# Listing live edges by the partition that owns them: one matmul in place of 80, placed one group earlier

## The chip, the cores and the metric

The kernel runs on one NeuronCore of a Trainium2 chip. The metric is device time in microseconds (us), the median of three runs. Engines are named as in the profile: PE (TensorE, with its weight loads as PEld), DVE (VectorE), ACT (ScalarE), POOL (GpSimd) and SP (SyncE, which issues most loads).

## What is computed

The layer is a graph attention with a residual and a layer norm, over N = 4096 nodes of H = 512 features and 8 heads. A 0/1 adjacency matrix says which scores count; 10000 given pairs (sub, obj) overwrite scores.

```python
att = ((q * k).sum(-1) / np.sqrt(DK)).T            # per pair and head
scores = jnp.zeros((HEADS, n, n)).at[:, sub, obj].set(att)
scores = jnp.where(mask[None], -jnp.inf, scores)   # mask: adjacency is 0
scores = scores.at[:, di, di].set(1e-07)
attn = jax.nn.softmax(scores, axis=2)
x = _layernorm(x + (attn.sum(axis=0) / HEADS) @ inst_feature)
```

A pair changes the result only where the adjacency holds a one off the diagonal; such a pair is called a live edge. With these inputs there are few: they fit into one tile of 128.

## The kernel before

The rows are worked in 8 groups of 512 (4 banks of 128 rows). A group goes through the 32 tiles of x in 8 chunks of 4. For a chunk, SP loads 1 MB of the adjacency; DVE marks the ones (`find_edges`, L579), adds the marks up for the neighbour counts (`add_edges`, L596, L603); ACT scales the marks by a power of two into the selection (L1084); PE multiplies the selection with the high and the low half of x (L1284, L1285), so 32 matmuls of 512 columns for a chunk. Two buffers hold marks and four hold selections, so DVE and ACT work some chunks ahead of PE. Groups 0 and 1 run together; the others follow one by one.

When PE has finished a group, ACT reads its banks (L1122) and scales the group's own rows (L1132, `own_parts`) during chunk 1 of the next; DVE mixes the rows in chunk 2 (`mix_rows`, L515, L518) and ACT finishes and sends them in chunk 3. The order on each engine is written out by hand; it is the order of issue, and each engine takes its own stream in order.

Edges are handled beside this. 125 partitions hold 80 pairs each (ET = 80). POOL gathers the adjacency value of all pairs, 80 gathers into `adj_val` (L400). In group 3 (SLOT_GROUP), behind chunk 2, DVE waits for them and counts (`edge_counts`, L653 to L659); PE makes each partition's base, the number of live edges in the partitions before it, with two small matmuls behind its own chunk 2 (`edge_bases`, L1309, L1310). Behind chunk 7 DVE computes the slot of every live edge (`edge_slots`, L664 to L677) and loads the number of tiles into a register. In group 4, behind chunk 1, DVE makes the list (`edge_list`, L681 to L714): it splits the two ends of each pair into two digits of 6 bits, then, for each tile, compares the 80 slots of a partition with the 128 lanes (`chosen`, L696, 125 x 80 x 128 results); PE, behind chunk 0 of group 4, loads the number of tiles (L1388) and brings the digits to their lanes with 80 matmuls of 4 columns (L1316); DVE puts the digits together (L702 to L706). Then it announces the list (`listed`, L714), for which POOL waits with its gathers of the ends' rows (L404) and SP with the weights, in front of the loads of group 5 (L358). Scores are computed in group 5, and the rest follows up to group 7, whose rows end the run; in the tail DVE waits for PE's banks and for rows that come back from DRAM (L526, L527).

## Time and profile before

| | us |
|---|---|
| median of three runs | 475.12 (474.96 to 475.25) |
| profiled execution | 475.02 |
| its span, first to last instruction | 473.3 |
| PE busy | 462.4 |
| DVE busy | 310.1 |
| ACT busy | 244.2 |
| POOL busy | 135.3 |

The profile is of one execution; all its times are from the start of the span. In a timeline a row gives the start, the duration, the engine, the line of the kernel and the tiles written and read; brackets give how long the engine had been idle and what released it. A busy PE is modelled at the end of each matmul: matmuls overlap, so that starts, not durations, tell its pace.

### The profile page before, as it was taken

The numbers are of one execution on the slowest core, as the hardware profiler recorded it, in microseconds if no ns is written. First come the engines' busy times: TensorE is split into PE (matmuls) and PEld (weight loads), VectorE is DVE, ScalarE is ACT, GpSimd is POOL, SyncE is SP. The second block draws the span as 40 slices with busy tenths as digits, with TensorE's granted clock in tenths as the row PEclk, the third lists the DMA queues.
The fourth block names the chain that finished last, engine by engine and source line by source line (L and its number), as shares of the span: only waits on it lengthen the run. The fifth ranks groups of instructions, "written<-read, shape, count | busy, mean of one in ns | idle before, by whom it ended". The sixth has DMA issues, their size and how long they took to land.

```text
span 473.3 us, 6231 instructions
## 1 busy us (share of the span) xinstructions
PE 462.4 (98%) x2234; PEld 212.6 (45%) x2234; DVE 310.1 (66%) x560; ACT 244.2 (52%) x390; POOL 135.3 (29%) x114
## 2 busy tenths in 40 slices
PE   8999999999999999999999999999999999999994
PEld 3344444444444444444454444444454444444441
DVE  6889999952947725747577437741559570795565
ACT  2453777724694932952328427840428580665302
POOL 1003888887888875000020000000002000010012
PEclk9999999999999999999999999999999999999998
DMA  8969999573494984882229957960407691672345
GB/s 277 352 230 420 355 352 332 188 246 106 133 380 136 367 293 119 291 332 89 90 97 332 388 249 271 347 271 1 158 21 245 252 372 62 238 244 77 89 114 155
DMA packets 32721, 107.35 MB, mean 227 GB/s; under 512 B 4850, under 2 KB 4975, under 8 KB 24754
## 3 DMA queue, kind: packets, MB, share of 16 engines
q1 hardware_dynamic: 20338, 86.87, 50.1%
q10 hardware_dynamic: 8912, 17.57, 10.3%
q0 software_dynamic: 3440, 2.51, 3.8%
q8 instruction: 18, 0.29, 0.2%
q14 instruction: 13, 0.11, 0.1%
HBM read 90.05 MB, written 17.30 MB: 227 GB/s over the span
## 4 chain that ended last, share of the span: by engine, by line
PE 85%; DVE 6%; DMA 3%; ACT 2%; issue 2%; SPq 1%; DVEq 0%
PE ps_g L1284 32%; PE ps_g L1285 32%; PE ps_g L1205 6%; PE ps_a L1205 3%; DMA adj_raw<-adj_t 3%; PE ps_a L1335 2%; PE ps_g L1302 1%; PE ps_b L1205 1%; PE ps_cnt L1205 1%; PE ps_g L1301 1%; DVE x_lo L611 1%; ACT sel L1084 1%; DVE row_max L618 1%; SPq L341 1%; ACT x_hi L1063 1%
## 5 line engine op out<-in xcount | busy, mean ns | idle before, releaser
L1284 PE MATMUL ps_g<-x_hi,sel 128*128 128x512 f16 x736 | 278.9, 379 | 0.7 <-ACT sel L1084 0.7
L1285 PE MATMUL ps_g<-x_lo,sel 128*128 128x512 f16 x736 | 278.9, 379 | 0.0
L1084 ACT ACTIVATE sel<-ind,down 128x512 bf16<-128x512 bf16 x246 | 155.2, 708 | 101.9 <-DVE ind L579 76.0
L400 POOL DMA_INDIRECT adj_val_space<-adj_t,adj_index_space x80 | 119.0, 1487 | 64.6 <-DVE adj_index_space L645 40.5
L1284 PEld LDWEIGHTS ps_g<-x_hi,sel 128*128 128x128 bf16 x736 | 72.1, 98 | 86.7 <-ACT sel L1084 1.2
L1285 PEld LDWEIGHTS ps_g<-x_lo,sel 128*128 128x128 bf16 x736 | 72.0, 98 | 85.7 <-issue 0.7
L579 DVE TENSOR_SCALAR ind<-adj_raw 128x2048 bf16<-128x2048 f32 x62 | 77.2, 1247 | 18.3 <-ACT sel L1084 9.6
L596 DVE TENSOR_TENSOR count<-count,ind 128x2048 bf16<-128x2048 bf16 x50 | 61.2, 1225 | 1.6
L1063 ACT ACTIVATE x_hi<-x_space,up 128x512 f16<-128x512 f32 x32 | 20.8, 712 | 39.1 <-DVE up L629 39.1
L515 DVE SCALAR_TENSOR_TENSOR y_row<-g_row,w_off,x_row 128x512 f32<-128x512 f32 x28 | 20.7, 740 | 22.3 <-ACT x_row L1132 13.9
L427 POOL COPY ends<-edge_sb 128x2 int32<-128x2 int32 x1 | 0.2, 183 | 106.1 <-DVE row_top L791 106.1
L1205 PE MATMUL ps_g<-x_lo,sel 128*128 128x512 f16 x112 | 28.7, 379 | 0.0
L1205 PE MATMUL ps_g<-x_hi,sel 128*128 128x512 f16 x112 | 26.0, 379 | 2.0 <-ACT sel L1084 1.1
L491 DVE COPY nd_row<-diag 128x4 f32<-128x4 f32 x8 | 1.6, 197 | 38.0 <-PE ps_cnt L1272 38.0
L1122 ACT ACTIVATE g_row<-ps_g 128x512 f32<-128x512 f32 x24 | 13.6, 591 | 24.3 <-PE ps_g L1285 24.0
L1132 ACT ACTIVATE x_row<-x_row,w_self 128x512 f32<-128x512 f32 x32 | 20.4, 710 | 8.8 <-DVE w_self L502 5.9
L1101 ACT ACTIVATE y_row<-y_row,shift,rstd 128x512 f32<-128x512 f32 x31 | 22.7, 801 | 0.9 <-DVE shift L557 0.9
L611 DVE SCALAR_TENSOR_TENSOR x_lo<-x_space,up,x_hi 128x512 f16<-128x512 f32 x32 | 22.1, 746 | 0.0
L618 DVE TENSOR_REDUCE row_max<-x_space 128x4 f32<-128x2048 f32 (+1 forms) x11 | 18.7, 1698 | 3.4 <-DMA x_space<-x 3.4
L518 DVE BATCH_NORM_STATS2 stats<-y_row 128x6 f32<-128x512 f32 x28 | 19.4, 694 | 1.0
L1107 ACT ACTIVATE std<-sq_sum,eps_col 128x4 f32<-128x4 f32 (+2 forms) x10 | 3.0, 297 | 31.9 <-DVE sq_sum L548 31.9
L408 POOL DMA_INDIRECT x_space<-g_table,g_ends x2 | 1.9, 948 | 59.1 <-DMA g_table<-g_row 58.8
(258 smaller groups left out, 350.4 us busy)
## 6 DMA issues: line engine op xcount, KB each, us to landing
adj_raw<-adj_t SPq DMA_DIRECT2D x62, 1024.0 KB, 7.0
x_row<-x SPq DMA_DIRECT2D x8, 1024.0 KB, 5.6
x_space<-x SPq DMA_DIRECT2D x7, 1024.0 KB, 14.3
g_table<-g_row ACTq DMA_DIRECT2D x7, 1024.0 KB, 4.7
out<-y_row ACTq DMA_DIRECT2D x7, 1024.0 KB, 10.1
adj_raw<-adj_t SPq DMA_DIRECT2D x8, 256.0 KB, 5.3
adj_val_space<-adj_t,adj_index_space POOLq DMA_INDIRECT x80, 4.9
row_table<-x_row ACTq DMA_DIRECT2D x1, 1026.0 KB, 7.8
```

The costliest lines, as they stand in the source:

```text
L400: pool.indirect_dma_start(out=adj_val[:, c:c + 1], out_offset=None, in_=adj_flat, in_offset=bass.IndirectOffsetOnAxis(ap=adj_index[:, c:c ...
L515: nc.vector.scalar_tensor_tensor(y_row[:, k], g_row[:, k], w_off[:, n:n + 1], x_row[:, k, 0:H], ALU.mult, ALU.add).then_inc(y_made, 1)
L579: nc.vector.tensor_scalar(ind[:, s % IND_BUFS], adj_raw[:, b], 1.0, None, ALU.is_equal).then_inc(ind_made, 1)
L596: nc.vector.tensor_tensor(total, total, ind[:, s % IND_BUFS], ALU.add).then_inc(ind_added, 1)
L611: nc.vector.scalar_tensor_tensor(x_lo[:, n], x_raw[:, n // TC % X_BUFS, n % TC], up[:, n:n + 1], x_hi[:, n], ALU.mult, ALU.subtract).then_ ...
L618: nc.vector.tensor_reduce(row_max[:, ts], x_raw[:, c % X_BUFS, t:t + count], AX.X, ALU.max, apply_absolute_value=True).then_inc(x_step, 1)
L1063: nc.scalar.activation(x_hi[:, n], x_raw[:, n // TC % X_BUFS, n % TC], ACT.Copy, scale=up[:, n:n + 1]).then_inc(hi_made, 1)
L1084: nc.scalar.activation(sel[:, s % SEL_BUFS, t], ind[:, s % IND_BUFS, t], ACT.Copy, scale=down[:, n:n + 1]).then_inc(sel_made, 1)
L1101: nc.scalar.activation(y_row[:, k], y_row[:, k], ACT.Identity, bias=shift[:, k:k + 1], scale=rstd[:, k:k + 1]).then_inc(out_made, 1)
L1205: last = nc.tensor.matmul(banks[g][k], sel[:, b, t, k * P:(k + 1) * P], x_part[:, n], start=start, stop=False)
L1284: nc.tensor.matmul(ps_g[k][:], w, x_hi[:, n], start=(n == 0), stop=False)
L1285: last = nc.tensor.matmul(ps_g[k][:], w, x_lo[:, n], start=False, stop=(n == NT - 1))
```

## The change

The listing goes by owner. For lane j of a tile, the owner is the partition whose live edges include the edge number j: its base is at most j, and j is below the base plus its own count. `mark_holders` compares the 128 lanes with the two bounds of each partition and makes one row of marks, 125 x 128. One matmul with this as weights brings to each lane the whole row of its owner: the four digits of its 80 pairs, the rank of each pair among the partition's live ones, and the base in two digits, 402 columns. DVE then picks, for each digit, the pair whose rank is the lane's number less the base, plus one (four instructions with a sum).

The steps are moved as well. The digits are split behind chunk 1 of group 3. The slots and the first holders are made behind chunk 5 of group 3. PE's part stands behind its chunk 3 of group 3, with a wait for the slots, a load of the number of tiles and a wait for the holders; the load in front of group 4 stays, without its wait. DVE reads the result behind chunk 7 of group 3, in front of group 4. The array of 125 x 80 x 128 results is no longer made.

```diff
@@ -108,7 +108,18 @@
+        list_table = sb("list_table", [EP, 5 * ET + 2], BF16)
+        digits = list_table[:, 0:4 * ET].rearrange("p (f t) -> p f t", t=ET)
+        rank = list_table[:, 4 * ET:5 * ET]
+        base_digits = list_table[:, 5 * ET:5 * ET + 2]
+        holder = sb("holder", [EP, P], BF16)
+        bounds = sb("bounds", [EP, 2], F32)
+        base_i = sb("base_i", [EP, 1], I32)
+        base_digits_i = sb("base_digits_i", [EP, 2], I32)
+        end_ranks = x_space[:, 0, 1, 0:ET + 2]
+        end_base = end_ranks[:, ET:ET + 2]
+        end_rank = sb("end_rank", [P, 1], F32)
+        end_mark = x_space[:, 0, 0, 0:4 * ET].rearrange("p (f t) -> p f t", t=ET)
...
@@ -663,49 +669,68 @@
             dve.wait_ge(base_made, 1)
             nc.vector.tensor_copy(base_total[:], ps_b[:, 0:2])
             dve.drain()
-            nc.vector.scalar_tensor_tensor(place[:], live_sum[:], base_total[0:EP, 0:1], live[:], ALU.add, ALU.subtract)
+            nc.vector.tensor_copy(bounds[:, 0:1], base_total[0:EP, 0:1])
+            nc.vector.tensor_tensor(bounds[:, 1:2], base_total[0:EP, 0:1], live_sum[:, ET - 1:ET], ALU.add)
+            nc.vector.tensor_copy(base_i[:], base_total[0:EP, 0:1])
             nc.vector.tensor_scalar(n_i[:], base_total[:, 1:2], float(P - 1), None, ALU.add)
             nc.vector.tensor_scalar(valid[:], seq[:], base_total[:, 1:2], None, ALU.is_lt)
+            nc.vector.scalar_tensor_tensor(rank, live_sum[:], 1.0, live[:], ALU.mult, ALU.mult)
             dve.drain()
             nc.vector.tensor_scalar(n_tiles[:], n_i[:], P.bit_length() - 1, None, ALU.logical_shift_right)
-            dve.drain()
-            nc.vector.tensor_scalar(n_tiles[:], n_tiles[:], 1.0, None, ALU.max)
-            dve.drain()
-
-            nc.vector.scalar_tensor_tensor(slot_f[:], place[:], -NONE, live[:], ALU.add, ALU.mult)
-            dve.drain()
-            nc.vector.tensor_scalar(slot_f[:], slot_f[:], NONE, None, ALU.add).then_inc(slots_made, 1)
-
-        def edge_list(dve, tiles):
+            nc.vector.tensor_scalar(base_digits_i[:, 0:1], base_i[:], P.bit_length() - 1, None, ALU.logical_shift_right)
+            nc.vector.tensor_scalar(base_digits_i[:, 1:2], base_i[:], P - 1, None, ALU.bitwise_and)
+            dve.drain()
+            nc.vector.tensor_copy(base_digits, base_digits_i[:])
+            nc.vector.tensor_scalar(n_tiles[:], n_tiles[:], 1.0, None, ALU.max).then_inc(slots_made, 1)
+            dve.drain()
+
+        def mark_holders(dve):
+
+            nc.vector.tensor_scalar(holder[:], lane[0:EP], bounds[:, 0:1], None, ALU.is_ge)
+            dve.drain()
+            nc.vector.scalar_tensor_tensor(holder[:], lane[0:EP], bounds[:, 1:2], holder[:], ALU.is_lt,
+                                           ALU.mult).then_inc(holder_made, 1)
+            dve.drain()
+            nc.vector.tensor_scalar(bounds[:], bounds[:], -float(P), None, ALU.add)
+            dve.drain()
+
+        def edge_digits(dve):
 
             s, o = pair_sb[:, :, 0], pair_sb[:, :, 1]
             for i, end in enumerate((s, o)):
 
                 nc.vector.tensor_scalar(digits_i[:, :, 2 * i], end, 6, None, ALU.logical_shift_right)
                 nc.vector.tensor_scalar(digits_i[:, :, 2 * i + 1], end, 63, None, ALU.bitwise_and)
+            dve.wait_ge(tables_made, 6)
             nc.vector.tensor_copy(lane[:], lane_i[:])
             nc.vector.memset(src_wide[:], 0.0)
             nc.vector.memset(key[:], 0.0)
             dve.drain()
-            nc.vector.tensor_copy(digits[:], digits_i[:])
-            dve.drain()
+            nc.vector.tensor_copy(digits, digits_i.rearrange("p t f -> p f t"))
+            dve.drain()
+
+        def edge_list(dve, tiles):
+
             with dve.Fori(0, tiles) as a:
 
-                nc.vector.tensor_copy(slot_16[:], slot_f[:])
-                dve.drain()
-                nc.vector.tensor_tensor(chosen, lane[0:EP].unsqueeze(1).to_broadcast([EP, ET, P]),
-                                        slot_16[:].unsqueeze(2).to_broadcast([EP, ET, P]), ALU.is_equal)
-                dve.drain()
-
-                nc.vector.tensor_scalar(slot_f[:], slot_f[:], -float(P), None, ALU.add).then_inc(chosen_made, 1)
                 dve.wait_ge(digits_out, a + 1)
-                nc.vector.tensor_copy(end_digits[:], ps_b[:, 0:4])
+                nc.vector.tensor_copy(end_ranks, ps_b[:, 4 * ET:5 * ET + 2])
+                dve.drain()
+                nc.vector.scalar_tensor_tensor(end_rank[:], end_base[:, 0:1], -float(P), seq[:, bass.ds(a, 1)],
+                                               ALU.mult, ALU.add)
+                dve.drain()
+                nc.vector.scalar_tensor_tensor(end_rank[:], end_rank[:], 1.0, end_base[:, 1:2], ALU.add, ALU.subtract)
+                dve.drain()
+                for f in range(4):
+                    nc.vector.scalar_tensor_tensor(end_mark[:, f], end_ranks[:, 0:ET], end_rank[:],
+                                                   ps_b[:, f * ET:(f + 1) * ET], ALU.is_equal, ALU.mult,
+                                                   accum_out=end_digits[:, f:f + 1])
                 dve.drain()
                 nc.vector.scalar_tensor_tensor(src[:, bass.ds(a, 1)], end_digits[:, 0:1], 64.0, end_digits[:, 1:2],
                                                ALU.mult, ALU.add)
                 nc.vector.scalar_tensor_tensor(key[:, bass.ds(a, 1)], end_digits[:, 2:3], 64.0, end_digits[:, 3:4],
                                                ALU.mult, ALU.add)
-                dve.drain()
+                mark_holders(dve)
             nc.vector.tensor_copy(edge_sb[:, :, 0], src_wide[:])
             nc.vector.tensor_copy(edge_sb[:, 0:ET, 1], key[:])
             nc.vector.memset(edge_sb[:, ET:ET + 1, 1], 0)
@@ -1034,10 +1059,15 @@
                     if c in after:
                         after[c]()
 
-            group(SLOT_GROUP, {2: lambda: edge_counts(dve)})
-            edge_slots(dve)
+            def first_holders():
+
+                edge_slots(dve)
+                mark_holders(dve)
+
+            group(SLOT_GROUP, {1: lambda: edge_digits(dve), 2: lambda: edge_counts(dve), 5: first_holders})
             tiles = dve.value_load(n_tiles[0:1, 0:1], min_val=1, max_val=ET)
-            group(SLOT_GROUP + 1, {1: lambda: edge_list(dve, tiles)})
+            edge_list(dve, tiles)
+            group(SLOT_GROUP + 1)
             group(SCORE_GROUP)
             edge_scores(dve, tiles)
             group(SCORE_GROUP + 1, {1: lambda: edge_maxima(dve, tiles),
@@ -1310,11 +1340,12 @@
                 nc.tensor.matmul(ps_b[:, 1:2], all_ones[:], live_total[:], start=True, stop=True).then_inc(base_made, 1)
 
             def edge_list():
+
+                pe.wait_ge(slots_made, 1)
+                tiles = pe.value_load(n_tiles[0:1, 0:1], min_val=1, max_val=ET)
                 with pe.Fori(0, tiles) as a:
-                    pe.wait_ge(chosen_made, a + 1)
-                    for c in range(ET):
-                        last = nc.tensor.matmul(ps_b[:, 0:4], chosen[:, c], digits[:, c], start=(c == 0), stop=(c == ET - 1))
-                    last.then_inc(digits_out, 1)
+                    pe.wait_ge(holder_made, a + 1)
+                    nc.tensor.matmul(ps_b[:, 0:5 * ET + 2], holder[:], list_table[:], start=True, stop=True).then_inc(digits_out, 1)
 
             def spread_field(column, dst):
 
@@ -1383,10 +1414,9 @@
 
             multiply_wide(pe)
             multiply_group(pe, WIDE)
-            multiply_group(pe, SLOT_GROUP, between={2: edge_bases})
-            pe.wait_ge(slots_made, 1)
+            multiply_group(pe, SLOT_GROUP, between={2: edge_bases, 3: edge_list})
             tiles = pe.value_load(n_tiles[0:1, 0:1], min_val=1, max_val=ET)
-            multiply_group(pe, SLOT_GROUP + 1, between={0: edge_list}, count_at=CH - 1)
+            multiply_group(pe, SLOT_GROUP + 1, count_at=CH - 1)
             multiply_group(pe, SCORE_GROUP, between={CH // 2: edge_products, CH - 2: edge_spread})
             multiply_group(pe, SCORE_GROUP + 1, between={1: lambda: spread_sources(0, row_field, row_spread),
                                                          2: edge_sums}, count_at=CH - 1)
```

## Rows read from the trace of the kernel before

**Rows 1.** page, section 4: shares of the chain that ended last, by engine

```profile
PE 85%; DVE 6%; DMA 3%; ACT 2%; issue 2%; SPq 1%; DVEq 0%
```

**Rows 2.** windows: busy of PE, PEld, DVE, ACT, POOL; clock, DMA share, GB/s

```profile
252.00:265.00 13.00, 12.34 (x58) 5.56 (x58) 10.35 (x10) 12.49 (x21) 0.00 (x0) 1.00 1.03 400
...
360.00:440.00 80.00, 80.00 (x385) 37.12 (x383) 50.27 (x92) 47.98 (x77) 2.14 (x3) 1.00 0.57 204
```

**Rows 3.** timeline, PE, group 3 (start, duration, line, shapes): chunk 3, then chunk 4

```profile
194.51 0.38 PE L1284 MATMUL ps_g<-x_hi,sel 128*128 128x512 f16 x1
...
201.42 0.38 PE L1284 MATMUL ps_g<-x_hi,sel 128*128 128x512 f16 x1
```

**Rows 4.** timeline, DVE, tail (in brackets: idle before, releaser)

```profile
458.47 0.75 DVE L531 SCALAR_TENSOR_TENSOR y_row<-ps_g,x_row 128x512 f32<-128x512 f32 x1 [2.71 <-DMA x_row<-row_table]
...
466.60 0.75 DVE L531 SCALAR_TENSOR_TENSOR y_row<-ps_g,x_row 128x512 f32<-128x512 f32 x1 [0.60 <-PE ps_g L1302]
```

**Rows 5.** timeline, PE, group 4: its start, and the listing behind chunk 0

```profile
229.14 0.38 PE L1284 MATMUL ps_g<-x_hi,sel 128*128 128x512 f16 x1
...
235.83 0.38 PE L1285 MATMUL ps_g<-x_lo,sel 128*128 128x512 f16 x1
236.05 2.16 PE L1316 MATMUL ps_b<-digits,x_space 125*128 125x4 bf16 x80
238.07 0.38 PE L1284 MATMUL ps_g<-x_hi,sel 128*128 128x512 f16 x1
```

**Rows 6.** timeline, PE, group 4: end of chunk 2, start of chunk 3

```profile
251.66 0.38 PE L1285 MATMUL ps_g<-x_lo,sel 128*128 128x512 f16 x1
252.71 0.39 PE L1284 MATMUL ps_g<-x_hi,sel 128*128 128x512 f16 x1 [0.66 <-ACT sel L1084]
```

**Rows 7.** timeline, DVE, group 4

```profile
220.87 10.82 DVE L696 TENSOR_TENSOR x_space<-lane,slot 125x10240 bf16<-125x10240 bf16 x1
...
238.25 0.16 DVE L702 COPY end_digits<-ps_b 128x4 f32<-128x4 f32 x1 [6.28 <-PE ps_b L1316]
...
240.26 1.16 DVE L579 TENSOR_SCALAR ind<-adj_raw 128x2048 bf16<-128x2048 f32 x1
...
248.83 1.23 DVE L579 TENSOR_SCALAR ind<-adj_raw 128x2048 bf16<-128x2048 f32 x1
```

**Rows 8.** timeline, ACT, group 4

```profile
230.45 2.56 ACT L1132 ACTIVATE x_row<-x_row,w_self 128x512 f32<-128x512 f32 x4 [0.51 <-ACT g_row L1122]
...
250.09 2.56 ACT L1084 ACTIVATE sel<-ind,down 128x512 bf16<-128x512 bf16 x4 [0.88 <-DVE ind L579]
```

**Rows 9.** timeline, DVE, group 3

```profile
176.14 0.75 DVE L515 SCALAR_TENSOR_TENSOR y_row<-g_row,w_off,x_row 128x512 f32<-128x512 f32 x1 [9.26 <-ACT x_row L1132]
...
187.63 0.24 DVE L653 SCALAR_TENSOR_TENSOR live<-adj_val_space,off_diag 125x80 f32<-125x80 f32 x1 [5.19 <-DMA adj_val_space<-adj_t,adj_index_space]
...
194.97 1.23 DVE L596 TENSOR_TENSOR count<-count,ind 128x2048 bf16<-128x2048 bf16 x1
198.40 1.23 DVE L579 TENSOR_SCALAR ind<-adj_raw 128x2048 bf16<-128x2048 f32 x1 [2.20 <-ACT sel L1084]
...
204.48 0.15 DVE L664 COPY base_total<-ps_b 128x2 f32<-128x2 f32 x1
...
206.10 0.20 DVE L677 TENSOR_SCALAR slot_f<-slot_f 125x80 f32<-125x80 f32 x1
...
215.51 0.17 DVE L491 COPY nd_row<-diag 128x4 f32<-128x4 f32 x1 [7.13 <-PE ps_cnt L1272]
```

**Rows 10.** tile view of n_tiles: duration ns min/median/max, first and last start us

```profile
L1388 PEldq TENSOR_LOAD <-n_tiles x1: 486/486/486, 225.3 to 225.3; - x1
```

**Rows 11.** lines by form, DVE: busy us, mean ns of one, idle before

```profile
L770 DVE SCALAR_TENSOR_TENSOR x_space<-x_space,key 128x128 f32<-128x128 f32 x1 | 0.3, 346 | 0.0
```

**Rows 12.** timeline, POOL, group 3: two of the 80 gathers

```profile
166.26 1.69 POOL L400 DMA_INDIRECT adj_val_space<-adj_t,adj_index_space  x1 [0.30 <-issue]
...
169.76 1.19 POOL L400 DMA_INDIRECT adj_val_space<-adj_t,adj_index_space  x1 [0.30 <-issue]
```

More of the change, by code:

```diff
@@ L110, in build @@
         index_part = digits_i.rearrange("p t f -> p (t f)")[:, 0:3 * ET].rearrange("p (i t) -> p i t", t=ET)
-        digits = sb("digits", [EP, ET, 4], BF16)
+        list_table = sb("list_table", [EP, 5 * ET + 2], BF16)
[10 more added lines that the diff above has]
+        end_mark = x_space[:, 0, 0, 0:4 * ET].rearrange("p (f t) -> p f t", t=ET)
         lane_i = sb("lane_i", [P, P], I32)
@@ L126, in build @@
         base_total = sb("base_total", [P, 2], F32)
-        place_space = sb("place_space", [P, ET], F32)
-        place = place_space[0:EP]
-        slot_f = sb("slot_f", [EP, ET], F32)
-        slot_16 = sb("slot_16", [EP, ET], BF16)
+        rep_late = sb("rep_late", [P, ET], F32)
         n_i = sb("n_i", [P, 1], I32)
@@ L154, in build @@
         out_slot = sb("out_slot", [P, ET], I32)
-        late, rep_late = live_sum_space, place_space
+        late = live_sum_space
         late_slot = adj_index_space
@@ L192, in build @@
         fix_part = x_space[:, 0, 2:4].rearrange("p t h -> p (t h)")[:, 0:H + 1]
-        chosen = x_space[:].rearrange("p b t h -> p (b t h)")[0:EP, 0:ET * P // 2].bitcast(BF16).rearrange("p (c j) -> p c j", j=P)
         pair_space = x_space[:, 2].rearrange("p t h -> p (t h)")
@@ L261, in build @@
         listed = sem("listed")
-        chosen_made = sem("chosen_made")
+        holder_made = sem("holder_made")
         digits_out = sem("digits_out")
@@ L689, in edge_list @@
             dve.drain()
-            nc.vector.tensor_copy(digits[:], digits_i[:])
+            nc.vector.tensor_copy(digits, digits_i.rearrange("p t f -> p f t"))
             dve.drain()
+        def edge_list(dve, tiles):
             with dve.Fori(0, tiles) as a:
-                nc.vector.tensor_copy(slot_16[:], slot_f[:])
+                dve.wait_ge(digits_out, a + 1)
+                nc.vector.tensor_copy(end_ranks, ps_b[:, 4 * ET:5 * ET + 2])
                 dve.drain()
-                nc.vector.tensor_tensor(chosen, lane[0:EP].unsqueeze(1).to_broadcast([EP, ET, P]),
-                                        slot_16[:].unsqueeze(2).to_broadcast([EP, ET, P]), ALU.is_equal)
+                nc.vector.scalar_tensor_tensor(end_rank[:], end_base[:, 0:1], -float(P), seq[:, bass.ds(a, 1)],
+                                               ALU.mult, ALU.add)
                 dve.drain()
-                nc.vector.tensor_scalar(slot_f[:], slot_f[:], -float(P), None, ALU.add).then_inc(chosen_made, 1)
-                dve.wait_ge(digits_out, a + 1)
-                nc.vector.tensor_copy(end_digits[:], ps_b[:, 0:4])
+                nc.vector.scalar_tensor_tensor(end_rank[:], end_rank[:], 1.0, end_base[:, 1:2], ALU.add, ALU.subtract)
[4 more added lines that the diff above has]
+                                                   accum_out=end_digits[:, f:f + 1])
                 dve.drain()
```

## The prediction

> **What bounds the kernel now.** I read the page's chain first: TensorE (PE) carries 85% of it [rows 1]. A long share of a chain is no proof that every part of it binds, so I next read PE's busy time in stretches: in the middle of the run PE is occupied for the whole of a stretch, as in 360 to 440 us, and the one stretch where more than a quarter of a microsecond is missing is 252 to 265 us, with 12.34 of 13.00 [rows 2]. Then I read the starts of single matmuls. A chunk of a group is 4 banks x 4 tiles x 2 halves = 32 wide matmuls; chunk 3 of group 3 starts at 194.51 and chunk 4 at 201.42 [rows 3], so a chunk is 6.91 us and one wide matmul 0.216, which I call the pitch. In the tail VectorE (DVE) stands once for rows from DRAM, at 458.47, but the last time, at 466.60, for PE's last bank [rows 4]. PE takes its stream in order, so a change is worth what it takes off or puts on PE's row of starts; work on the other engines counts only where PE's next start waits for it.
>
> **Part 1, the 80 one-hot matmuls go.** The listing's block starts at 236.05 us, one pitch behind the wide matmul of 235.83, so without waiting; the next wide one starts at 238.07 [rows 5]. The block is 2.02 us of PE, 0.025 us for each of 80, whole on the path: -2.02 us.
>
> **Part 2, one matmul comes in.** It moves 402 columns of bf16. No such form is in the trace. Its nearest rows are a wide matmul of 512 columns, 0.216 us [rows 3], and the listing's own of 4 columns, 0.025 us [rows 5]; these are the bounds. It is nearer to the wide one; by columns 402/512 x 0.216 = 0.17 us, which I take. Below nothing it can't go, as it takes a place of its own in PE's order: +0.17 us.
>
> **Part 3, the long listing on DVE goes.** From 220.87 us one comparison of 125x10240 takes DVE 10.82 us, then DVE stands 6.28 us until PE has done the 80 matmuls; only at 240.26 does it find the edges of chunk 2, and, after mixing the rows of group 3, at 248.83 those of chunk 3 [rows 7]. ScalarE (ACT) selects chunk 3 from 250.09 for 2.56 us [rows 8], and PE's next start behind 251.66 is at 252.71: 1.05 us where 0.216 is due, so 0.83 us lost [rows 6]. The change takes the comparison out of group 4. What is late next there? DVE can find chunk 2 right behind chunk 1; then the row mix stands for ACT's scaled own rows, as it does in group 3, where no listing is in the way (176.14 [rows 9]). ACT scales them from 230.45 [rows 8]; mixing starts some 0.8 us behind, and lasted in group 3 from 176.14 until the next stand began, 187.63 - 5.19 = 182.44 [rows 9], 6.3 us. So chunk 3 is found at 231.3 + 6.3 + 1.2 = 238.8 and selected by 241.4. PE wants it at 229.14 + 3 x 6.91 = 249.9 [rows 5]. That is over 8 us of cover, so the stall doesn't come back a chunk later: -0.83 us.
>
> **Part 4, what is moved ahead of PE in group 3.** The digits now follow chunk 1 of group 3: 8 small instructions. The old slots took from 204.48 to 206.30 for 8 such, 1.82 us or 0.23 each with their drains [rows 9], so 1.8 us. Behind them DVE stands 9.26 us for ACT in the kernel before, and again 5.19 us for the last gather, until 187.63 [rows 9]: hidden. Without those stands it would be 1.8 us of DVE, for which ACT's selections run ahead.
> The bases are known when PE has run two small matmuls just before 194.51 [rows 3]. DVE adds chunk 5 until 194.97 + 1.23 = 196.20 [rows 9]. There the new slots and the first holder row now stand: 12 instructions until the number of tiles is announced, 2.7 us, and two more until the holders, 3.2 us by the same price. So tiles at about 198.9, holders at about 199.4. The find of chunk 6, which stands until 198.40 anyway [rows 9], slips by some 1.2 us, and PE wants chunk 6 only two chunks behind 201.42, at 215.2: hidden.
> Here is the **new wait**. Behind chunk 3 PE now has a wait for the tiles, a register load, a wait for the holders, and behind these chunk 4 and all that follows. Chunk 3 ends at 201.42 [rows 3]. The same load at its old place began at 225.3 and took 0.49 us, and group 4's first matmul, behind it, still started on its pitch at 229.14 [rows 5, 10]: PE's sequencer is 3.8 us ahead of its matmuls, and the load was free. Giving the load and the loop's registers twice its length, the tiles must be there by about 200.4, so 1.5 us to spare; the holders by 201.4, so 2.0 us. I take nothing; bounds are 0 and, with no cover, 1.0 us. The load that stays at the old place loses its wait and stays free.
>
> **Part 5, reading the result on DVE.** It now follows chunk 7 of group 3, in front of chunk 0 of group 4. Chunk 7 was counted at 204.48 [rows 9], now by 205.7. From the result to the next find took 238.25 to 240.26, 2.0 us [rows 7]. New are a register load (0.49 on PE, I take 0.9), four picks of 125x80 with a sum (0.35 for 128x128 [rows 11], taken as 0.45 with the sum's readout), and some 8 small steps at 0.23: 2.0 + 0.9 + 1.8 + 1.8 = 6.5 us. So until about 212.2, and chunk 0 found at 213.4. In the kernel before, DVE stands here for 7.13 us until 215.51 [rows 9], and PE wants chunk 0 at 229.14 [rows 5]: hidden. The list is announced some 28 us sooner. So GpSimd (POOL) gathers its first ends sooner, and SyncE (SP), whose queue waits for the list ahead of the weights, is still past it in time; its loads move up with DVE's finds, some 10 us, and PE needs weights only in the middle of group 5: nothing.
>
> **A rule against the change.** The gathers of the adjacency values release the whole chain of part 4. Beside a find of DVE one of them took 1.69 us, in DVE's long stand 1.19 [rows 12]. So the digits, moved in among them, may push their end by 0.5 to 1.0 us, at the outside 1.8, out of 1.5 us to spare. The Trainium skill, page "SBUF — State Buffer", says in the section "Who interferes with whom" that a VectorE instruction in a 2-port mode blocks GpSimd for its whole length, and in "SBUF: two separate sides" that GpSimd then can't write the descriptors of its DMAs; the direction of those two rows agrees. If by that rule all 1.8 us fell on the gathers, PE would stand for 0.3 us and the sum were -2.38 us, 472.7 us.
>
> **Sum.** -2.02 + 0.17 - 0.83 = -2.68 us. The profiled execution took 475.02 us (span 473.3 and 1.7 around it), so 472.34 there; the median of the three runs is 475.12, 0.10 above: 472.4 us. The bounds of part 2 give 472.3 and 472.5, an uncovered load 473.4.
>
> **The rivals.**
> 1. The forecast, 472.4 us (472.0 to 472.8): chance 0.74.
> 2. PE stands briefly at its new wait, or part of the 0.83 us reappears elsewhere. For it: 1.5 us to spare is thin beside the gathers' slip. Against: each term of that margin was taken long. Price 0.3 to 1.5 us, time about 473.2: chance 0.11.
> 3. The gain is taken back in the tail, by the chain through DRAM. For it: DVE's stand at 458.47 [rows 4]. Against: DVE's last stand is for PE 8 us later, and the steps of that chain start from matmuls of the last group, so they move up with PE. Time 474.4 to 475.3: chance 0.09.
> 4. Slower: PE stands long at the wait behind chunk 3 of group 3, with no way round it. The chain of gathers, counts, finds and slots must be 1.5 us late before PE stands at all, 1.5 + 2.68 = 4.2 us to break even and 5.1 to be measurably slower. At 0.5 us each that takes ten more of the 80 gathers at the slow pace [rows 12]; the digits reach one to three. Time then about 476.5: chance 0.06.
>
> About 0.2% (0.95 us) is what a measurement of this kernel can tell from no change. Faster by more, under 474.17, are cases 1 and 2: 0.85; within it case 3: 0.09; slower case 4: 0.06. The range takes in case 1 and nearly all of case 2: 471.9 to 473.6.
>
> **What would show it.** Right: in group 3 the wide matmuls stay on pitch across the end of chunk 3, with one matmul of about 0.17 us between; no start in group 4 is a microsecond late; DVE's stand of 7.13 us shrinks to about 2; the tail is as long as before. Wrong: a PE start behind chunk 3 released by DVE's holders (cases 2 and 4), the gathers' end well behind 187.6 us, or a stand for DRAM as DVE's last in the tail (case 3).

## The result

The kernel after takes 471.14 us (median of 6 runs, 470.28 to 472.02). In the same session the kernel before took 475.10 (6 runs, 473.71 to 475.98). The ratio is 0.9926, with a 95% interval of 0.9912 to 0.9941. The forecast was 472.4, in a range of 471.9 to 473.6: the direction was right, and the time came out below the range.

The profiled execution of after took 470.42 us, its span is 468.7. So it is 4.60 us shorter than the one of before (475.02), where 2.68 were forecast. PE is busy for 460.1 us (462.4 before), DVE for 302.0 (310.1), ACT for 244.3, POOL for 133.4.

To see where the 4.60 us lie I cut each profile at two matmuls that both kernels have. The first is the one that opens the last chunk of groups 0 and 1, the second the last wide matmul of all. The *start* goes to the first cut, the *middle* from there to the start of the last matmul, the *tail* from there to the end of the span; 1.74 us lie around the span. These are the two cuts of before, and under them those of after (timeline, PE):

```profile
104.37 0.38 PE L1257 MATMUL ps_g<-x_hi,sel 128*128 128x512 f16 x1
...
466.18 0.38 PE L1302 MATMUL ps_g<-x_lo,sel 128*128 128x512 f16 x1
```

```profile
103.21 0.38 PE L1287 MATMUL ps_g<-x_hi,sel 128*128 128x512 f16 x1
...
462.34 0.38 PE L1332 MATMUL ps_g<-x_lo,sel 128*128 128x512 f16 x1
```

| us | start | middle | tail | time |
|---|---|---|---|---|
| before | 104.37 | 361.81 | 7.10 | 475.02 |
| after | 103.21 | 359.13 | 6.34 | 470.42 |
| difference | -1.16 | -2.68 | -0.76 | -4.60 |

The middle, which holds all that the change touches, is shorter by the 2.68 us of the forecast's sum. The miss lies in the two outer parts.

**The middle of after, step by step.** Across the end of chunk 3 of group 3 the wide matmuls keep their pitch, and one matmul of 0.18 us stands between (timeline, PE; answers [rows 3]):

```profile
200.04 0.38 PE L1315 MATMUL ps_g<-x_lo,sel 128*128 128x512 f16 x1
200.25 0.34 PE L1348 MATMUL ps_b<-list_table,holder 125*128 125x402 bf16 x1
200.43 0.38 PE L1314 MATMUL ps_g<-x_hi,sel 128*128 128x512 f16 x1
```

In group 4, where PE stood 0.66 us in front of chunk 3 [rows 2, 6], it doesn't stand any more: chunk 3 starts at 248.87, one pitch behind the matmul of 248.66. In the 30 us around that start the idle time of PE's matmuls, the last number of these lines, is nought (groups of PE's instructions, 225 to 255 us; in front of it the busy us and the mean ns of one):

```profile
L1314 PE MATMUL ps_g<-x_hi,sel 128*128 128x512 f16 x71 | 26.9, 379 | 0.0
L1315 PE MATMUL ps_g<-x_lo,sel 128*128 128x512 f16 x70 | 26.5, 379 | 0.0
```

ACT begins to select chunk 3 of group 4 some 11 us before PE wants it (timeline, ACT; answers [rows 8]):

```profile
237.78 2.56 ACT L1114 ACTIVATE sel<-ind,down 128x512 bf16<-128x512 bf16 x4 [0.88 <-DVE ind L585]
```

On DVE the digits and the reading of the result are taken out of stands, which shrink: 9.26 to 7.98 us for the digits, 7.13 to 4.30 for the reading. The stand for the last gather is 4.96 us, about what it was (5.19, and 4.95 in a second profile of before) (timeline, DVE; answers [rows 9]):

```profile
174.98 0.75 DVE L521 SCALAR_TENSOR_TENSOR y_row<-g_row,w_off,x_row 128x512 f32<-128x512 f32 x1 [7.98 <-ACT x_row L1162]
...
186.23 0.24 DVE L659 SCALAR_TENSOR_TENSOR live<-adj_val_space,off_diag 125x80 f32<-125x80 f32 x1 [4.96 <-DMA adj_val_space<-adj_t,adj_index_space]
...
196.87 0.35 DVE L691 SCALAR_TENSOR_TENSOR holder<-lane,bounds,holder 125x128 bf16<-125x128 bf16 x1
...
204.47 0.24 DVE L717 COPY x_space<-ps_b 128x82 f32<-128x82 f32 x1 [0.70 <-issue]
...
214.52 0.39 DVE L497 COPY nd_row<-diag 128x4 f32<-128x4 f32 x1 [4.30 <-PE ps_cnt L1302]
```

### The profile page after: what moved, and what is told of

Same layout as the page of the kernel before. It is cut to its first block, busy times and chain, and to the rows that moved or that the text cites. A ratio compares the mean times of both kernels' runs of the same rounds, so it can differ in the third digit from the quotient of the medians.

```text
span 468.7 us, 6098 instructions
## 1 busy us (share of the span) xinstructions
PE 460.1 (98%) x2155; PEld 210.8 (45%) x2155; DVE 302.0 (64%) x577; ACT 244.3 (52%) x390; POOL 133.4 (28%) x114
## 4 chain that ended last, share of the span: by engine, by line
PE 94%; DMA 2%; DVE 1%; SPq 1%; ACT 1%; issue 0%; DVEq 0%
PE ps_g L1314 34%; PE ps_g L1315 34%; PE ps_g L1235 9%; PE ps_a L1235 4%; PE ps_b L1235 2%; PE ps_cnt L1235 2%; DMA x_space<-x 2%; PE ps_a L1366 2%; PE ps_g L1332 1%; PE ps_g L1331 1%; SPq L347 1%; PE ps_g L1288 1%; PE ps_g L1287 1%; ACT x_hi L1093 1%; DVE row_max L624 0%; PE ps_a L1352 0%
```

## Experiments: is the middle the forecast's sum, and is the rest by chance?

First both kernels again, unchanged, on one chip: are the start and the tail the change's, or do they vary by themselves? (Each ratio below is to the runs of the kernel before in the same session.)

> The kernel before once more, unchanged. Theory M (middle only): the change is worth the 2.68 us that the two traces show between chunk 4 of group 3 and the last matmul; the other 1.2 us at the start and 0.8 us in the tail of the two profiled executions are the spread of single executions. Then this kernel's own start (the first matmul of the last chunk of groups 0 and 1, at 104.37 us in the profile before, 103.21 in that of after) and its tail (last matmul to the end, 7.10 and 6.34 us) move by up to a microsecond from profile to profile, and some of its times lie 1 us from others. Theory S (start and tail belong to the change): 104.4 and 7.1 again, within 0.3 us.

> The changed kernel once more, unchanged. Theory M: 2.3 to 3.1 us under the kernel before on the same chip, and a start and tail that needn't be 103.2 and 6.34 us. Theory S: 3.5 to 4.6 us under it, start within 0.3 us of 103.2, tail within 0.3 of 6.3. Both: the stretch from the last chunk of groups 0 and 1 to the last matmul is 2.68 us shorter than before, 361.81 to 359.13 us.

Measured: before again 474.59 us (473.51 to 475.92, 12 runs), ratio to the other runs of before 0.9992 [0.9978, 1.0006]. After again 470.90 (470.43 to 471.08, 6 runs), 0.9914 [0.9898, 0.9930]. The profile of before has start 103.42, middle 361.81, tail 6.62; that of after 103.25, 359.13 and 6.33. The middles repeat to 0.01 us. The times alone speak for theory S: after again is 3.69 us under before again, where M had 2.3 to 3.1, and its start and tail are those of its first profile. The parts speak against it: the start of before is this time 0.95 us earlier, and its tail 0.48 shorter, with nothing changed, so the start's 1.16 us are not the change's. Over all 14 profiles of this document the start lies between 103.21 and 104.56 us, and kernels with either listing have early and late ones. One place where it comes in is seen on DVE: in the first profile of before it stood 0.91 us for the second load of x, in that of after 0.17 (timeline, DVE, before and then after):

```profile
16.21 2.29 DVE L618 TENSOR_REDUCE row_max<-x_space 128x4 f32<-128x2048 f32 x1 [0.91 <-DMA x_space<-x]
```

```profile
15.46 2.29 DVE L624 TENSOR_REDUCE row_max<-x_space 128x4 f32<-128x2048 f32 x1 [0.17 <-DMA x_space<-x]
```

Then the parts of the middle, one at a time.

```diff
-                    for c in range(ET):
-                        last = nc.tensor.matmul(ps_b[:, 0:4], chosen[:, c], digits[:, c], start=(c == 0), stop=(c == ET - 1))
+                    last = nc.tensor.matmul(ps_b[:, 0:4], chosen[:, 0], digits[:, 0], start=True, stop=True)
```

> The kernel before with one of the 80 one-hot matmuls in place of all (the digits are then those of one pair in 80: this leaves out part of the listing). The sum's part 1: 79 x 0.025 = 1.99 us less, with the stretch from the last chunk of groups 0 and 1 to the last matmul at 359.8 us. The late start of chunk 3 in group 4 stays at about 0.8 us, as DVE, PE and ACT all move up together behind the listing. If a shorter program of PE were what shortens the start (one form of theory S), the start is 103.2 and the time 3 us less.

Measured: 472.20 us (471.30 to 473.89, 6 runs), 0.9944 [0.9923, 0.9965]. The middle is 359.85; the start, 104.44, is a late one, so a shorter program of PE doesn't make it early. In place of 2.02 us the listing takes PE 0.03, and chunk 3 still starts late (timeline, PE):

```profile
236.12 0.17 PE L1315 MATMUL ps_b<-digits,x_space 125*128 125x4 bf16 x1
236.15 0.38 PE L1284 MATMUL ps_g<-x_hi,sel 128*128 128x512 f16 x1
...
250.81 0.39 PE L1284 MATMUL ps_g<-x_hi,sel 128*128 128x512 f16 x1 [0.69 <-ACT sel L1084]
```

The other way round, 79 small matmuls are put into after:

```diff
+                    for c in range(ET - 1):
+                        nc.tensor.matmul(ps_b[:, 504:508], holder[:], list_table[:, 0:4], start=True, stop=True)
                     nc.tensor.matmul(ps_b[:, 0:5 * ET + 2], holder[:], list_table[:], start=True, stop=True).then_inc(digits_out, 1)
```

> The kernel after with 79 four-column matmuls into an unused corner of ps_b ahead of its one listing matmul. No work is left out. Theory M (the middle is the sum of the prediction, matmul by matmul): 79 x 25 ns = 2.0 us come back, the stretch from the first of the last chunk of groups 0 and 1 to the last matmul is 361.1 us instead of 359.13, the tail stays 6.33, and the time is 473.0 us (471.0 and 2.0), with the rest of the distance to before (474.9) in the late start of 0.83 and in the tail. If the matmuls weren't what the 2.0 us were, the time stays at 471.0.

Measured: 473.23 us (472.58 to 473.98, 12 runs), 0.9976 [0.9966, 0.9987], with a middle of 361.11 and a tail of 6.33. The 79 cost 1.98 us (timeline, PE):

```profile
200.48 2.12 PE L1349 MATMUL ps_b<-list_table,holder 125*128 125x4 bf16 x79
202.46 0.33 PE L1350 MATMUL ps_b<-list_table,holder 125*128 125x402 bf16 x1
202.63 0.38 PE L1314 MATMUL ps_g<-x_hi,sel 128*128 128x512 f16 x1
```

So part 1 holds in both directions. For part 3, the late start of chunk 3 in group 4, there are two readings: DVE's comparison of 10.82 us is too long, or DVE's wait for the result stands in the wrong place. The next kernel keeps all work and only lets DVE read the result behind the row mix; the one after it shortens the comparison and leaves the wait.

```diff
...
-            group(SLOT_GROUP + 1, {1: lambda: edge_list(dve, tiles)})
+            group(SLOT_GROUP + 1, {1: lambda: edge_list(dve, tiles), 2: lambda: edge_read(dve)})
```

Here `edge_read` holds the wait for `digits_out` and what follows it; in front of it `edge_list` does one comparison without its loop over tiles.

> The kernel before, but DVE reads the 80 matmuls' result behind chunk 2's row mix instead of in front of chunk 2 (written for one tile, which these inputs need). All work is kept, the comparison of 10.8 us and the 80 matmuls too. If DVE's stand for PE's listing in front of chunk 2 makes PE's late start (the place of the wait): 0.83 us less, no late start in group 4, the stretch at 361.0 us. If the comparison's length makes it, as the prediction's heading had it: no change. Theory S adds nothing here.

Measured: 473.15 us (472.16 to 473.63, 7 runs), 0.9961 [0.9943, 0.9978]; middle 360.97, which is 0.84 us less than before's. The comparison is as long as before, DVE finds chunk 2 right behind it, and no matmul of chunk 3 waits (timeline, DVE):

```profile
220.75 10.82 DVE L694 TENSOR_TENSOR x_space<-lane,slot 125x10240 bf16<-125x10240 bf16 x1
...
231.78 1.23 DVE L579 TENSOR_SCALAR ind<-adj_raw 128x2048 bf16<-128x2048 f32 x1
...
240.39 0.15 DVE L702 COPY end_digits<-ps_b 128x4 f32<-128x4 f32 x1
```

```diff
-                nc.vector.tensor_tensor(chosen, lane[0:EP].unsqueeze(1).to_broadcast([EP, ET, P]),
-                                        slot_16[:].unsqueeze(2).to_broadcast([EP, ET, P]), ALU.is_equal)
+                nc.vector.tensor_tensor(chosen[:, 0:8], lane[0:EP].unsqueeze(1).to_broadcast([EP, 8, P]),
+                                        slot_16[:, 0:8].unsqueeze(2).to_broadcast([EP, 8, P]), ALU.is_equal)
...
```

> The kernel before with a comparison of 8 of the 80 columns of slots, and the 80 matmuls taking those 8 in turn: the digits are not those of the edges, and everything behind them is computed with wrong edges. Theory of the place (the late start of chunk 3 in group 4, 0.82 us, comes of VectorE waiting there for TensorE's 80 matmuls, which start behind chunk 0 of group 4 wherever the comparison ends): VectorE's comparison takes about 1.1 instead of 10.8 us, its wait for ps_b grows by as much, the late start of 0.82 stays, the stretch is 361.81 and the time that of before, 474.6. Theory of the length (the prediction's words: the comparison is what makes VectorE late): the late start goes, the stretch is 361.0 and the time 0.8 less.

Measured: 474.32 us (473.44 to 475.13, 11 runs), 0.9995 [0.9984, 1.0006]; middle 361.82. The comparison is 1.22 us, the wait grows from 6.28 to 15.89, and chunk 3 is as late as in [rows 6] (timelines, DVE and PE):

```profile
220.35 1.22 DVE L696 TENSOR_TENSOR x_space<-lane,slot 125x1024 bf16<-125x1024 bf16 x1
...
237.74 0.16 DVE L702 COPY end_digits<-ps_b 128x4 f32<-128x4 f32 x1 [15.89 <-PE ps_b L1316]
...
252.20 0.39 PE L1284 MATMUL ps_g<-x_hi,sel 128*128 128x512 f16 x1 [0.66 <-ACT sel L1084]
```

Nine tenths of DVE's longest instruction, 9.6 us, were worth nothing, and moving a wait was worth 0.84 us of the middle. DVE waits there for PE's place in its order: the 80 matmuls stand behind chunk 0 of group 4, whenever the comparison ends.

## Experiments: how much is there to spare at the new wait?

The copies write a tile that is not in use, and put off what is announced in group 3.

```diff
+                for _ in range(6):
+                    nc.vector.tensor_copy(x_space[:, 3], x_space[:, 2])
+                    dve.drain()
                 edge_slots(dve)
                 mark_holders(dve)
```

> The kernel after with six copies of 128x2048 of an unused tile on VectorE ahead of the slots in group 3, so that the holders come later by about 7.4 us (6 x 1.23, by VectorE's other rows of that shape). No work is left out. The theory of the cover (the new wait in front of chunk 4 of group 3 costs nothing in after because the holders come about 1.75 us before TensorE is through with chunk 3): a stand of about 5.6 us (7.4 less 1.75) in front of the listing matmul, the stretch 364.7 us instead of 359.13, the time 476.6, above the 474.6 of before. A theory without that price (TensorE has other work to put there): the stretch 359.1 and 471.0.

> The same with one copy, about 1.23 us, which is less than the 1.75 to spare. No work is left out. The theory of the cover: no stand of TensorE in front of the listing matmul, the stretch 359.1 us, the time 471.0. If the time to spare is less than it is read, a stand of up to 1.2 us and 472.2.

Measured with six copies: 478.52 us (478.09 to 479.72, 4 runs), 1.0091 [1.0072, 1.0109], slower than before; middle 365.58, which is 6.45 more than after's. Two things add up. PE stands for the holders, so that the next wide matmul starts 5.15 us later than in after; and then it is at half clock (the summary of PE's waits, and windows as above, with the granted clock in the third column from the right):

```profile
PE ps_b L1351 <- DVE holder L691: 4.9, 1, 4.9
```

```profile
199.00:201.50 2.50, 2.50 (x13) 1.07 (x11) 2.35 (x3) 1.84 (x4) 0.00 (x0) 1.00 0.92 302
206.90:209.40 2.50, 2.50 (x7) 0.95 (x7) 2.47 (x3) 1.38 (x3) 0.00 (x0) 0.50 0.26 49
209.80:212.00 2.20, 2.20 (x12) 1.02 (x11) 2.13 (x3) 2.20 (x5) 0.00 (x0) 1.00 0.98 410
```

Behind the stand the granted clock is 0.50, the lower of the two levels, 1.2 GHz, and six matmuls start 0.427 us apart instead of 0.216: 1.3 us, which no expectation had. 5.15 and 1.30 are the 6.45, where 5.6 was expected. The expected time, 476.6, was missed by 1.9 us, 0.9 of them in the middle; what the rest is was not told apart from the start's chance.

Measured with one copy: 471.07 us (470.70 to 472.33, 4 runs), 0.9924 [0.9908, 0.9939], so no cost to be seen in the median. But the profiled execution is the one of 472.33, and there PE stands: the wide matmul behind the listing starts 0.74 us later than in after. So the 1.75 us to spare that I had read from one profile are not always there. The view of n_tiles in after, in after again, and with one copy (duration in ns, first and last start):

```profile
L1345 PEldq TENSOR_LOAD <-n_tiles x1: 1261/1261/1261, 196.5 to 196.5; - x1
```

```profile
L1345 PEldq TENSOR_LOAD <-n_tiles x1: 1113/1113/1113, 197.7 to 197.7; - x1
```

```profile
L1348 PEldq TENSOR_LOAD <-n_tiles x1: 1302/1302/1302, 200.2 to 200.2; - x1
```

The first two are the same kernel with the same start (103.21 and 103.25), and the load begins 1.2 us apart, as the last gather does: it starts at 183.39 and at 184.66. From the load PE's sequencer needs 1.1 to 1.3 us, and 0.8 more to the end of the loop's branch. The branch ends 95.31 and 96.35 us behind the first cut; the listing matmul of after starts 97.04 behind it. So there are 1.7 or 0.7 us to spare, by when the gathers end; in two later kernels with after's listing, 1.9. In the execution with one copy the last gather is as late as in after again (81.40 and 81.41 us behind the first cut, 80.18 in after), and the slots come 1.37 us later than there: more than the 0.7 to spare, and less than the 1.7. The late gathers need not be the work of the moved digits: in read_later, whose listing is before's, the last one starts 81.82 behind the cut.

## Experiments: the tail

In the tail nothing of the change is computed, and still these two tails of before are longer (7.10 and 6.62) than after's (6.34 and 6.33). The last write of y is issued 3.88 us behind the last matmul in both kernels. In after it moves alone; in before the last gathers of POOL (q0) and ACT's earlier write (q10) still move beside it (DMA queues from the start of that write to the end of the span, before and then after):

```profile
q1 hardware_dynamic: 144, 0.26, 28.3%
q10 hardware_dynamic: 69, 0.12, 12.8%
q0 software_dynamic: 17, 0.05, 4.7%
```

```profile
q1 hardware_dynamic: 144, 0.26, 35.1%
```

Alone its packets take 0.83 us from first to last, beside the others 1.62 in this execution and 1.17 in the second one of before; there the gathers' packets end 0.1 us ahead of it, and only ACT's write moves beside it. These three gathers fetch the ends of a next tile of edges, of which this input has none. Ahead of them POOL waits until its scatter of the edge's row to `out` has landed. That stand and the first gather (timeline, POOL, before and then after):

```profile
461.66 0.18 POOL L465 COPY g_ends<-digits_space 128x1 int32 x1 [4.17 <-DMA out<-x_space,row_index]
...
463.18 1.00 POOL L408 DMA_INDIRECT x_space<-x,ends  x1 [1.09 <-issue]
```

```profile
456.28 0.18 POOL L471 COPY g_ends<-digits_space 128x1 int32 x1 [2.98 <-DMA out<-x_space,row_index]
...
457.81 1.00 POOL L414 DMA_INDIRECT x_space<-x,ends  x1 [1.10 <-issue]
```

The first gather is 3.00 us ahead of the last matmul in before and 4.53 ahead in after. To price their meeting with the last write, they were left out of before and of after:

```diff
...
-                next_ends(a)
-                gather(x_src, x, 0).then_inc(own_in, 16)
-                gather(x_obj, x, 1, obj_ends).then_inc(obj_in, 16)
-                gather(g_src, g_table, 0, g_ends).then_inc(g_src_in, 16)
-
-                pool.wait_ge(own_in, 16 * a + 32)
-                pool.wait_ge(g_src_in, 16 * a + 32)
```

> The kernel before without the three gathers with which GpSimd fetches the ends of a next tile of edges behind the late fix, and without the wait for them: only one tile of edges is computed. Theory T (the last write of y is late in before because GpSimd's three gathers, 787 KB, are still moving beside it): the last write takes 0.83 us instead of 1.17 to 1.62, the tail is 6.33 us, the stretch stays 361.81, the time falls from 474.9 to 473.9 to 474.5. Theory W (it is late because of ScalarE's own row writes or a fetch of program that lie in the tail of before): tail 6.6 to 7.1, time 474.9.

> The kernel after without the three gathers of a next tile's ends behind the late fix: only one tile of edges is computed. In after those gathers begin some 4.4 us before the last matmul and are through before the last write, so by the theory that it is their meeting with the last write that costs (0.5 to 1 us of before's median), nothing is to be had here: stretch 359.13, tail 6.33, time 470.9 to 471.15 as after. If the gathers cost by their number and not by when they come, the tail falls below 6.33 and the time by some 0.4 us.

Measured: before without them takes 473.88 us (473.00 to 474.10, 12 runs), 0.9982 [0.9971, 0.9994], and its tail is 6.33. The 29 runs of before beside it go from 473.23 to 476.19, and 20 of them lie above the 474.10. After without them takes 471.25 (471.04 to 471.75, 5 runs), 0.9932 [0.9919, 0.9946], like after; tail 6.32. So the meeting costs before 0.5 us in the median, and after nothing. In a single run it may cost more: the slowest run of before lies 2.1 us above the slowest without the gathers, but no profile shows more than 0.8 us.

Why do the gathers come late in before? I looked first at the late fix of the edge's row, which they follow: it has a gap on DVE there that after hasn't (timeline, DVE, before):

```profile
452.24 0.69 DVE L929 BATCH_NORM_STATS2 fix_stats<-x_space 128x6 f32<-128x512 f32 x1
453.38 0.16 DVE L931 TENSOR_TENSOR fix_small<-fix_stats 128x1 f32<-128x1 f32 x1 [0.45 <-issue]
```

The code around it is the same in both kernels; only its place in DVE's program differs, by 20 instructions as I counted them (DVE's records in the traces give 22). So 20 small ones were put in front of it in before, and 108 in after, where with the change's own 20 that makes 128:

```diff
+            def fill(lo, hi):
+
+                for i in range(lo, hi):
+                    nc.vector.memset(pad[:, i:i + 1], 0.0)
...
```

> The kernel before with 20 one-column clears of a spare tile added to VectorE's program in the last group, in a stand of 14.5 us, so that the instructions behind them stand 20 places further in VectorE's program, as they do in the kernel after. No work is left out. Theory P (the tail's surplus comes of the place in VectorE's program: the read of the statistics in the edge's late fix stands 1.11 us behind bn_stats in before, 0.75 in after, and everything that GpSimd then issues is late): the gap falls from 1.11 to 0.75 us, the edge's out scatter is issued 10.05 us ahead of the last matmul instead of 9.68, the tail is 6.33 us instead of 6.6 to 7.1, the stretch stays 361.81, and the time falls from 474.9 to 474.0 to 474.5. Theory M (the place in the program doesn't matter; the surplus is a matter of chance or of the listing itself): gap 1.11, scatter at 9.68, tail 6.6 to 7.1, time 474.9.

> The kernel after with 108 one-column clears of a spare tile on VectorE, 54 in a stand of 18 us in group 5 and 54 in one of 14.5 us in the last group: the late fix stands 108 places further, 128 in all from its place in before, and so where it stood in before if the program comes in blocks of 128 instructions. No work is left out. Theory P: the gap behind bn_stats is 1.11 us again (0.75 in after), the edge's out scatter is issued 9.68 us ahead of the last matmul (10.05), the tail goes to 6.4 to 7.1 us in part of the executions, the stretch stays 359.13, and the time rises from 471.0 to 471.3 to 472.0. Theory M: gap 0.75, tail 6.33, time 471.0.

Measured: before with 20 takes 473.80 us (472.95 to 474.89, 12 runs), 0.9989 [0.9979, 0.9999]; tail 6.31, the scatter 10.05 us ahead of the last matmul, and no gap. After with 108 takes 471.15 (471.02 to 471.97, 6 runs), 0.9935 [0.9921, 0.9949]; its gap is back, one instruction earlier in the listing, in front of bn_stats, and its scatter is at 9.69 (timelines, DVE):

```profile
451.42 0.69 DVE L930 BATCH_NORM_STATS2 fix_stats<-x_space 128x6 f32<-128x512 f32 x1
452.19 0.16 DVE L932 TENSOR_TENSOR fix_small<-fix_stats 128x1 f32<-128x1 f32 x1
```

```profile
448.54 0.75 DVE L953 SCALAR_TENSOR_TENSOR x_space<-x_space,w_zero 128x512 f32<-128x512 f32 x1
449.73 0.69 DVE L955 BATCH_NORM_STATS2 fix_stats<-x_space 128x6 f32<-128x512 f32 x1 [0.44 <-issue]
450.51 0.16 DVE L957 TENSOR_TENSOR fix_small<-fix_stats 128x1 f32<-128x1 f32 x1
```

So the gap of 0.37 us hangs on the place in DVE's program, not on what DVE computes: counted in the trace's records of DVE, it stands in after with 108 exactly 128 places behind where it stands in before. A packet of 8 KB on the queue of kind "instruction" follows each of the two gaps by 0.7 to 0.8 us; that the gap is a fetch of program is argued from that, not shown.

The second half of the expectation missed: with the gap back, after's tail stayed at 6.32 and its time didn't rise. Two other kernels have the gap and a short tail. In the table, scatter and first gather are us ahead of the last matmul:

| profile | gap | scatter | first gather | tail |
|---|---|---|---|---|
| before | yes | 9.68 | 3.00 | 7.10 |
| before again | yes | 9.68 | 3.27 | 6.62 |
| one_of_80 | yes | 9.69 | 3.59 | 6.32 |
| short_compare | yes | 9.69 | 3.84 | 6.33 |
| after with 108 | yes | 9.69 | 3.72 | 6.32 |
| before with 20 | no | 10.05 | 3.96 | 6.31 |
| after | no | 10.04 | 4.53 | 6.34 |

The tail goes with the first gather, and that hangs less on the gap than on the scatter's landing. POOL stands for it 4.17 and 3.90 us in the two long tails and 2.87 to 3.68 in the ten other profiles that have these gathers. Of the 1.53 us by which before's first gather is later than after's, the gap is 0.37 and this stand 1.19. Why the scatter lands late in one execution and not in the next was not found.

## Why the prediction was wrong, point by point

- **What bounds the kernel**: right. PE's starts set the middle, and it is short by what they lost. PE's share of the chain rose from the 85% of [rows 1] (page, section 4):

```profile
PE 94%; DMA 2%; DVE 1%; SPq 1%; ACT 1%; issue 0%; DVEq 0%
```

- **Part 1** (-2.02): right, in both directions: -1.96 in the middle with one matmul of 80, +1.98 with 79 more.
- **Part 2** (+0.17): the row has 0.18, from 200.25 to 200.43.
- **Part 3** (-0.83): the size was right (0.84 with the wait moved), its name was not. The prediction put it under "the long listing on DVE goes". What cost was where DVE's wait stood, in front of the find of chunk 2; the comparison's length cost nothing.
- **Part 4**, the new wait: right that it costs nothing, for half of the reason. The load was priced at 0.49 us doubled [rows 10], with the loop in it; the load alone took 0.9 to 1.3 us in the six profiles in which PE didn't stand for the holders, with 0.8 of loop behind. That the spare time came out near the 1.5 us reckoned is luck: DVE made up for the load, as slots and holders took 2.3 us instead of 3.2. To spare were 1.7 us in one profile of after and 0.7 in the next.
- **Part 5**: hidden, as said; the stand shrank from 7.13 to 4.30 us, not to 2, as the reading took 5.3 us and not 6.5.
- **The gathers beside the digits**: a slip of 0.5 to 1.0 us was feared, and none came of them: the last gather starts 80.18 us behind the first cut in after, 80.41 and 80.19 in the two profiles of before. The slip of 1.2 us in after again has its like in read_later, where the digits aren't moved. In after the gather that lay wholly beside the digits took 1.19 us, those before and after it 1.78 and 1.60 (timeline, POOL):

```profile
160.90 1.78 POOL L406 DMA_INDIRECT adj_val_space<-adj_t,adj_index_space  x1 [0.31 <-issue]
162.98 1.19 POOL L406 DMA_INDIRECT adj_val_space<-adj_t,adj_index_space  x1 [0.30 <-issue]
164.48 1.60 POOL L406 DMA_INDIRECT adj_val_space<-adj_t,adj_index_space  x1 [0.30 <-issue]
```

  The rule weighed there (the Trainium skill, page "SBUF — State Buffer", section "Who interferes with whom": a VectorE instruction in a 2-port mode blocks GpSimd for its length) was not what these small instructions did to that gather. Whether they run in such a mode no run here shows. The prediction also misread the slow row of [rows 12]: it took the gather of 166.26 to lie beside a find, but DVE was adding marks then (L596, 165.66 to 166.89). The slow gathers of these rows begin while DVE finds.
- **Rival 3**: not seen. In the tail DVE's stand for DRAM went from 2.71 to 1.92 us, and its last stand is for PE as before (timeline, DVE; answers [rows 4]):

```profile
453.48 0.75 DVE L537 SCALAR_TENSOR_TENSOR y_row<-ps_g,x_row 128x512 f32<-128x512 f32 x1 [1.92 <-DMA x_row<-row_table]
...
462.76 0.75 DVE L537 SCALAR_TENSOR_TENSOR y_row<-ps_g,x_row 128x512 f32<-128x512 f32 x1 [0.60 <-PE ps_g L1332]
```

- **Rival 4**: its mechanism exists, and its price was a little low. A chain 7.7 us late would cost 7.7 - 1.5 - 2.68 = 3.5 us over before by its numbers; it cost 4.0, 3.8 of them in the middle. PE's stand was shorter than that reckoning has it, but it brought six matmuls at half clock behind it. Rival 2's brief stand was seen once, with one copy: 0.74 us.
- **The sum is the step that failed.** It set -2.68 against one execution, 475.02 us, and the median beside it, and put what start and tail would do at nothing: that execution's start (104.37, where 103.21 to 104.56 occur) and tail (7.10, where 6.3 is the least) went into the forecast as they were; the text behind it says "the tail is as long as before". In the two profiles start and tail are -1.92 of the -4.60. With the mean start of the 14 profiles, 103.95, and a tail of 6.33, after is 1.74 + 103.95 + 359.13 + 6.33 = 471.15 us, close to its two medians, 471.14 and 470.90. By the same sum before is 473.83, the 473.88 of before without its spare gathers. Its own medians, 474.34 to 475.10, are 0.5 to 1.3 us higher: 0.5 is the meeting in the tail, as priced in the session of 474.34; what the rest is in the other sessions was not told apart from the start's chance.
- **The range** came from the bounds of part 2, the rivals and a spread of three runs, 474.96 to 475.25. These three lay close by luck: 62 later runs of before go from 473.23 to 476.57. The start alone varies by 1.35 us; that in the range would have put 471.1 inside.

So 2.68 us of the gain are the change's work, the same in both pairs of profiles and, without the spare gathers, in a third. About 0.5 us more is the meeting in the tail, which before has and after hasn't; that is shown by leaving the gathers out of both. That after escapes it because its program is some 20 instructions longer on DVE is not shown: the 20 took it from before (0.9989, with 0.9999 the upper end of the interval), but giving the gap back to after didn't bring it there. The rest of what the first two profiles differ by was the start's chance.

## What to carry to other kernels

Set a sum against the parts of a profile that vary by themselves, not against the whole of one execution: cut at two instructions that both kernels have, and put the range of the start and of the tail from several runs into the forecast's range. When an engine is late behind a long instruction and a wait, ask which of the two holds it: shortening 10.82 us to 1.22 changed nothing, and moving the wait behind other work gave 0.84 us. Transfers that nobody needed were not free at the end of this kernel: behind and beside them the last write took up to 1.62 us instead of 0.83.

## What the runs showed of the chip that I had not expected

- A load of a register from memory on PE's sequencer took 0.9 to 1.3 us at its new place behind chunk 3 of group 3 (six profiles), 0.49 there when PE stood (with six copies), and 0.31 to 0.49 at its old place [rows 10], where PE was multiplying as well. What makes the difference was not found.
- DVE's program has places where the same instructions start 0.37 us later: in before and in after with 108, 128 of DVE's records apart.
- After a stand of 4.9 us the granted clock was 0.50 for about 2.5 us; after the stands of 0.66 us in group 4 of before [rows 6] no matmul was slower.
